# Loading the first slots again behind the store of the next tile

**Profile.** The page is one execution under the profiler, slowest core; times in us unless marked ns, Lnnn a source line. Parts: engine busy times, 40 slices in busy tenths (PEclk is TensorE's granted clock), DMA queues, the critical chain, the costliest instruction groups (busy, mean ns, idle before and its releaser), DMA issues.

```text
span 1166.4 us, 81616 instructions
## 1 busy us (share of the span) xinstructions
PE 763.7 (65%) x36096; PEld 723.1 (62%) x36096; DVE 366.6 (31%) x513; ACT 343.6 (29%) x641; POOL 498.8 (43%) x3334
## 2 busy tenths in 40 slices
PE   4477777667666676666666766766666666666670
PEld 4466676656665666566656666666666666665660
DVE  1133333333323332323232333323333233323330
ACT  2133333323322332233223322322233223322330
POOL 1255555444444444444444434444454344444441
PEclk8799999998999989999999999989999899999996
DMA  9989999999999999999999999999999999999953
GB/s 388 419 334 409 415 420 418 425 425 422 422 419 422 425 420 424 423 424 420 423 420 412 410 401 408 404 402 410 413 405 397 410 401 412 402 405 402 405 230 148
DMA packets 41018, 466.44 MB, mean 400 GB/s; under 512 B 6144, under 2 KB 6144, under 8 KB 8192
## 3 DMA queue, kind: packets, MB, share of 16 engines
q1 hardware_dynamic: 36864, 457.52, 94.9%
q0 software_dynamic: 4096, 8.40, 2.0%
HBM read 226.49 MB, written 247.79 MB: 407 GB/s over the span
## 4 chain that ended last, share of the span: by engine, by line
DMA 55%; PE 16%; SPq 14%; issue 5%; POOL 4%; ACT 2%; DVE 1%; POOLq 0%; DVEq 0%
DMA row_buf<-sparse_dram 55%; SPq L108 11%; PE turned_ps L141 9%; PE gram_ps L154 7%; POOL row_buf L243 4%; SPq L104 3%; ACT emb_t L216 2%; DVE gram_rows L191 1%; POOL out_dram L245 0%; SPq L107 0%; POOLq L245 0%; POOLq L240 0%; POOLq L53 0%; SPq L103 0%; DVEq L189 0%
## 5 line engine op out<-in xcount | busy, mean ns | idle before, releaser
L243 POOL COPY row_buf<-gram_rows 128x25 f32<-128x25 f32 (+24 forms) x3200 | 438.9, 194 | 641.8 <-DVE gram_rows L191 641.8
L141 PE MATMUL turned_ps<-ident,row_buf 128*128 128x128 f32 x3328 | 456.2, 302 | 221.4 <-DMA row_buf<-sparse_dram 196.4
L216 ACT COPY emb_t<-turned_ps 128x384 f32<-128x384 f32 (+1 forms) x640 | 342.3, 552 | 791.9 <-PE turned_ps L141 782.8
L141 PEld LDWEIGHTS turned_ps<-ident,row_buf 128*128 128x128 f32 x3328 | 425.9, 157 | 234.2 <-issue 234.2
L154 PEld LDWEIGHTS gram_ps<-emb_t 128*32 128x32 f32 x32768 | 297.3, 109 | 182.0 <-issue 181.8
L154 PE MATMUL gram_ps<-emb_t 128*32 128x25 f32 x32768 | 307.5, 192 | 154.2 <-ACT emb_t L216 134.8
L185 DVE COPY emb_t<-turned_ps 128x384 f32<-128x384 f32 (+1 forms) x384 | 235.7, 635 | 331.1 <-PE turned_ps L141 319.2
L191 DVE STREAM_TRANSPOSE gram_rows<-gram_ps 128x800 f32<-128x800 f32 x128 | 130.2, 1017 | 441.2 <-PE gram_ps L154 441.2
L245 POOL DMA_DIRECT2D out_dram<-dense_dram x128 | 67.2, 525 | 2.0 <-issue 2.0
L216 ACT ACT_TABLE_LOAD x1 | 1.3, 1283 | 1.1 <-PEq L262 1.1
L202 DVE MEMSET emb_t<- 128x768 f32 x1 | 0.7, 698 | 1.5 <-PEq L262 1.5
## 6 DMA issues: line engine op xcount, KB each, us to landing
out_dram<-row_buf SPq DMA_DIRECT2D x128, 1826.5 KB, 45.5
row_buf<-sparse_dram SPq DMA_DIRECT2D x128, 1664.0 KB, 45.6
out_dram<-dense_dram POOLq DMA_DIRECT2D x128, 64.0 KB
```

The costliest lines, as they stand in the source:

```text
L141: last = nc.tensor.transpose(at, row_buf[:, u, f * D:(f + 1) * D], ident[:, :])
L216: nc.scalar.copy(dst, src).then_inc(gathered[c % TBANKS], 1)
L243: last = nc.gpsimd.tensor_copy(row_buf[:, u, at:at + NL - f], gram_rows[u % 2][:, f, f + 1:NF])
```

**Starting point.**

| | before |
|---|---|
| median of 3 runs | 1168.32 us |
| the profiled execution | 1167.95 us, span 1166.4 us |
| busy share: PE, PEld, POOL, DVE, ACT | 65%, 62%, 43%, 31%, 29% |
| DMA | 466.44 MB, mean 400 GB/s over the span |
| DMA engines, busy tenths in 40 equal slices | 9989999999999999999999999999999999999953 |
| chain that ended last | DMA row_buf<-sparse_dram 55%, PE 16%, SPq 14% |
| one load, one store | 1664.0 KB, 1826.5 KB |
| issue to landing, median | load 45.6 us, store 45.5 us |

**Reference program.**

```python
def _L0_rec_ref(sparse_features, dense_features):   # (16384, 3328), (16384, 128), float32
    _IU, _JU = np.triu_indices(26, k=1)
    emb = sparse_features.reshape(16384, 26, 128)
    gram = jnp.einsum('bfd,bgd->bfg', emb, emb)
    interactions = gram[:, _IU, _JU]
    return jnp.concatenate([sparse_features, interactions, dense_features], axis=1)
```

**Patch.** Behind the first 36 stores the loads follow another rule. Behind the store of tile t they go up to tile t + 11 for t = 0 to 5, t + 10 for 6 to 11, t + 9 for 12 to 17, t + 8 for 18 to 23, and t + 7 from tile 24 on, as before. The load of tile t + 11 waits for the landing of the store of tile t - 1, that of t + 10 for the store of tile t - 2, and so on. In each tile where the lead shrinks by one, no load is issued. The loop over groups of 12 tiles starts at the fourth group.

```diff
+EASE = 6
+START_GROUPS = 3
...
-            def group(g, n, first=False, last=False):
+            def group(g, n, last=False):
                 for u in range(n):
                     store(g, u)
 
-                    if not (first and u + AHEAD < SLOTS or last and g * SLOTS + u + AHEAD >= tiles):
+                    if not (last and g * SLOTS + u + AHEAD >= tiles):
                         load(g, u + AHEAD)
...
             for u in range(SLOTS):
                 load(0, u, first=True)
-            group(0, SLOTS, first=True)
-            with sp.Fori(1, whole - 1) as g:
+            eased = EASE * (SLOTS - 1 - AHEAD)
+            loads = SLOTS
+            for t in range(START_GROUPS * SLOTS):
+                store(t // SLOTS, t % SLOTS)
+                while loads <= t + SLOTS - 1 - min(t, eased) // EASE:
+                    load(0, loads)
+                    loads += 1
+            with sp.Fori(START_GROUPS, whole - 1) as g:
                 group(g, SLOTS)
             group(whole - 1, SLOTS, last=True)
             group(whole, rest, last=True)
```

**After the run.** Change in run time: +0.19%.

| | before | with the change |
|---|---|---|
| median of 22 runs each | 1167.79 us (1166.11 to 1170.75) | 1169.95 us (1167.08 to 1173.16) |
| the profiled execution | 1167.95 us, span 1166.4 us | 1171.97 us, span 1170.4 us |
| DMA, mean over the span | 400 GB/s | 399 GB/s |
| chain that ended last | loads 55% | loads 51%, stores 17% |

The ratio is 1.0019, with a 95% interval of 1.0012 to 1.0027: the change costs about 2 us. Forecast were 1162.4 us.

What follows compares the result with a forecast made beforehand. The prediction took the DMA queues to bound the kernel: 6.7 us won by closing the early gap in DMA rate, less 0.8 us for a short queue around 56 us, gives 1168.3 - 5.9 = 1162.4 us, range 1159.5 to 1166.3 us.

Steps and rivals of the forecast that it cites:

- the hole: Between 58 and 90 us the DMA rate is 395, 237, then 360 GB/s; for some 25 us only stores move.
- The DMA queues bound the kernel, and the hole is there: From 200 to 300 us the queues are always busy at 423 GB/s; between 58 and 90 us the rate drops.
- The first early load: The thirteenth load, issued at 79.10 us before, goes once the first store has landed, at an estimated 56 us.
- The hole costs 6.7 us, the bytes that it lacks against 423 GB/s: Between 58 and 90 us, shortfalls against 423 GB/s cost 0.8, 4.4 and 1.5 us, together 6.7 us.
- What is won at the start reaches the end, as the queues stay full: Queues stay full up to the last two of 40 slices, so the last tiles start earlier by what is won.
- the sum: The shortfall between 58 and 90 us against 423 GB/s: 0.8 + 4.4 + 1.5 = 6.7 us.
- From tile 24 on the order is that of before, so nothing is left behind: Bytes and transfers stay the same, and from tile 24 on the order is that of before; no time given.
- The way to the slower side: Early loads wait for stores just issued; queues dry 0.5 us at 24 tiles, 12 us lost, about 1174 us; slower: 0.09.

**Why the prediction was wrong.**

The forecast was 6 us faster, and the change made the kernel about 2 us slower (ratio 1.0019, 1.0012 to 1.0027). Main cause: one of the 16 DMA engines is slower than the others and sets the time; in the long middle, tiles 32 to 120, its part of a store lands every 8.97 us before and every 8.99 us after the change. In the hole that the change fills it still had transfers queued, so there was little to win. The loss comes with the lead, by which the loads go up to 11 tiles ahead of the store and not 7: for the first 24 tiles SyncE waits for stores issued shortly before, and that engine's stores are slow for longer.

- *The DMA queues bound the kernel, and the hole is there.* Right. The six stores without a load leave 237 GB/s between 70 and 80 us, and the change makes 418 of it. The first early load was forecast at 56 us and went at 58.37 us.
- *The hole costs 6.7 us, the bytes that it lacks against 423 GB/s.* This step failed. A mean over 16 engines was taken for the rate of the one that ends last. Between the stores of tiles 2 and 5 the first engine's landings are 20.6 us apart, the last engine's 17.4 us; at the 4.7 us that a store takes it later, three stores are 14.1 us. So an estimate of what the last engine lost between these stores is 3.3 us at most, not 6.7, and it never ran empty: when the next transfer was issued, it still had 1.0 us or more to do. Two runs bear this out. With early loads behind the first eight stores only, and the old order from there on, the hole was closed too (422 GB/s), and the kernel gained about 1 us, which can't be told from nothing (ratio 0.9991, 0.9979 to 1.0003). With the hole of the kernel before made longer by one store, some 1.6 us were lost and not the 4 us of the load held back; by two stores, some 3.4 us and not 8. Hardly any of that is idle time of the last engine (0.2 us in the first trace, none in the second); there the store that it began with next to nothing queued took it 7.0 and 7.2 us, against 5.8 and 6.0 us for the same stores before.
- *What is won at the start reaches the end, as the queues stay full.* This step failed too. With the change the first of the 16 engines lands its part of tile 32's store 6.6 us earlier, about the gain of the sum, but that of tile 120's store 3.5 us later: the gain went to engines that run ahead of the slowest, and did not last. With the change the rate falls from 422 to 407 GB/s from about 400 us on and before it only after 600 us; yet the last engine keeps its pace of 9.0 us per tile through the fall in both. At the fall the other engines, some 35 us ahead, stop running further ahead. It isn't the loss.
- *From tile 24 on the order is that of before, so nothing is left behind.* The order is, but the last engine's part of tile 32's store lands at 341.2 us in place of 338.9, after the same transfers.
- *The way to the slower side.* The prediction named it: SyncE waits at a load for the store just issued, and a ready store stands behind that wait. In the first 460 us SyncE did wait 166.9 us for landings (none before). It priced it as queues running dry, 12 us against 6.7 won, 1174 us. The queues did not run dry (1.00 to 1.01 in the DMA share); what grew is the time of the last engine's stores, 293.6 us against 288.5 for tiles 2 to 59, while the loads took 232.0 against 234.1. With the lead kept until tile 48, SyncE waited 347.7 us, the same stores took 299.7 us, and the kernel 1174.61 us (ratio 1.0049, 1.0035 to 1.0063). So the loss grows with the length of the lead: no loss with the lead given back by tile 8, about 2 us with it given back by tile 24, about 6 us by tile 48. What in the lead does it is open. The slow stores go with a short queue over the whole traces (means of 5.5 to 5.8 us with three to six transfers queued, 4.7 to 4.8 us with ten), but not tile by tile, and no run separates the short queue, SyncE's wait and the loads being further ahead.

The lag of that engine isn't made by GpSimd's copies: without them it was 33 to 34 us at tile 120 in both kernels, and the change gained nothing there either (1139.06 against 1135.05 us).

**What to carry to other kernels.**

A hole in the mean DMA rate is worth what the slowest of the engines loses in it. Before pricing one, compare the first and the last of the 16 increments of a transfer's semaphore on both sides of it: if the last engine still has work whenever the next transfer is issued, filling the hole may bring little, as here. And a load that is brought forward behind the landing of a store just issued puts that engine's lag into the issuing queue, ahead of stores that are ready; here a lead given back within 8 tiles cost nothing, one of 24 tiles about 2 us, and one of 48 tiles about 6 us.

**What the runs showed of the hardware.**

- The 16 DMA engines of one transfer ended up to 36 us apart, about four tiles, with one engine last and a second some 14 to 17 us behind the first; at the very end the last engine worked on for 15.4 us after the fifteenth had landed its part (13.9 us with the change).
- SyncE's issue of a DMA took 0.3 to 1.1 us while up to eight transfers were queued at the slowest engine, and 3.7 us (median; 0.3 to 8.9 us) with ten; more than ten never were. After the last of the twelve loads at the start, this came at about 199 us before and 227 us with the change.
- The same engine needed a mean of 5.5 to 5.8 us for a store of 1826.5 KB while three to six transfers were queued, and 4.7 to 4.8 us with ten; a store begun with next to nothing queued took it 7.0 and 7.2 us. This was not expected, and its cause is open.
